# A graph network on one core: rank rows in two buffers by unit parity, bounds fetched eight at a time, node rows loaded from ScalarE's queue

## What was changed

Rank rows get two buffers for each half, chosen by the parity of the unit, in the space of the `keep` arena. SyncE may load the rank rows of a unit once L1087 of two units before has ended; it also waits until those of the unit before have landed. The eight starts of a unit are fetched in one step, and no run-time assertion stands behind them; the same holds for the tile starts on TensorE (eight for a pair, fetched ahead of L959), the last ranks on VectorE and the row starts on SyncE (two for a pair). The two ends of the inner loop of units are fetched in one step on all engines. In all SAGE rounds but round 1, ScalarE issues the load of the node rows, right after it has copied `h_t` of the unit before, and SyncE issues only that of unit 0.

```diff
+    act_loads = [r for r in sage_rounds if ROUNDS[r][1] != "norm_ln"]
...
+        ranks_in = [keep[:, s * 4 * UNIT:(s + 1) * 4 * UNIT].bitcast(F32).rearrange("p (o j f) -> p o j f", o=2, j=RPP)
+                    for s in range(2)]
...
+        def ranks_at(s, u, j):
+            if isinstance(u, int):
+                return ranks_in[s][:, u & 1, j, :]
+            return ranks_in[s][:, bass.ds(u & 1, 1), j, :].rearrange("p o f -> p (o f)")
+        def table_values(engine, t, most):
+            _, values = nc.values_load_multi_w_load_instructions(
+                t, engines=[engine], min_val=0, max_val=most,
+                skip_runtime_bounds_check_because="counts of distinct destinations, bounded by the number of edges")
+            return values
...
-                lo = eng.value_load(end[0:1, bass.ds(i, 1)], min_val=0, max_val=UNITS - 3)
-                hi = eng.value_load(end[0:1, bass.ds(i + 1, 1)], min_val=0, max_val=UNITS - 3)
+                _, (lo, hi) = nc.values_load_multi_w_load_instructions(end[0:1, bass.ds(i, 2)], engines=[eng.engine],
+                                                                       min_val=0, max_val=UNITS - 3)
...
-                def load_ranks(u, s, r=r):
-                    _, ends = nc.values_load_multi_w_load_instructions(
-                        rank_ends[0:1, bass.ds(first_window(u, s), RPP)], engines=[mybir.EngineType.SP], min_val=0, max_val=EPAD)
-                    sp.wait_ge(mm_ready[s], mm_ready.at(r, u))
-                    sp.sem_inc(sp_turn, 1)
-                    for j in range(RPP):
-                        sp.dma_start(agg_in[s][:, j, :], rank_rows[bass.ds(ends[j], P)]).then_inc(ranks_loaded[s], 16)
+                def load_ranks(u, r=r):
+                    ends = table_values(mybir.EngineType.SP, rank_ends[0:1, bass.ds(first_window(u, 0), 2 * RPP)], EPAD)
+                    for s in range(2):
+                        sp.wait_ge(mm_ready[s], mm_ready.at(r, u - 1))
+                        sp.sem_inc(sp_turn, 1)
+                        sp.wait_ge(ranks_loaded[s], ranks_loaded.at(r, u))
+                        sp.sem_inc(sp_turn, 1)
+                        for j in range(RPP):
+                            sp.dma_start(ranks_at(s, u, j), rank_rows[bass.ds(ends[s * RPP + j], P)]).then_inc(ranks_loaded[s], 16)
...
-                    if not isinstance(u, int) or u + 2 <= UNITS:
+                    if r not in act_loads and (not isinstance(u, int) or u + 2 <= UNITS):
                         load_h(u + 2)
...
                 def sage_pair(i, r=r):
+                    more = not (isinstance(i, int) and i == PAIRS - 1)
+                    if more:
+                        starts = starts_of(i + 1)
...
-                            last = pe.matmul(o_bank[s][:, j * P:(j + 1) * P], hot_node[s][:, j, :], agg_in[s][:, j, :],
+                            last = pe.matmul(o_bank[s][:, j * P:(j + 1) * P], hot_node[s][:, j, :], ranks_at(s, u, j),
...
-                def turned(u, s, r=r):
+                def turned(u, s, r=r, h_of=h_of):
...
                     act.activation(wide(h_t[s]), ht_bank[s][:], ACT.Copy).then_inc(ht_ready[s], 1)
+                    if r in act_loads and (not isinstance(u, int) or u + 1 <= UNITS):
+                        act.dma_start(flat(h_in[s]), group_dram(h_of, u + 1, s, r)).then_inc(h_loaded[s], 16)
```

More of the change, by code:

```diff
@@ L637, in write_rows @@
                 def write_rows(i, r=r):
+                    low = i * -2 + (BLOCKS - 2)
+                    starts = table_values(mybir.EngineType.SP, row_starts[0:1, bass.ds(low, 2)], P + EPAD)
                     for q in range(2):
-                        start = sp.value_load(row_starts[0:1, bass.ds(block_of(i, q, r), 1)], min_val=P, max_val=P + EPAD)
                         sp.wait_ge(y_ready[q], y_ready.at(r, i + 1))
@@ L644, in write_rows @@
                         sp.sem_inc(sp_turn, 1)
-                        sp.dma_start(rank_rows[bass.ds(start, BLOCK)].rearrange("(c p) f -> p c f", p=P),
+                        sp.dma_start(rank_rows[bass.ds(starts[1 - q], BLOCK)].rearrange("(c p) f -> p c f", p=P),
                                      y_rows[q][:]).then_inc(rows_out[q], 16)
-                def load_ranks(u, s, r=r):
-                    _, ends = nc.values_load_multi_w_load_instructions(
-                        rank_ends[0:1, bass.ds(first_window(u, s), RPP)], engines=[mybir.EngineType.SP], min_val=0, max_val=EPAD)
-                    sp.wait_ge(mm_ready[s], mm_ready.at(r, u))
-                    sp.sem_inc(sp_turn, 1)
-                    for j in range(RPP):
-                        sp.dma_start(agg_in[s][:, j, :], rank_rows[bass.ds(ends[j], P)]).then_inc(ranks_loaded[s], 16)
+                def load_ranks(u, r=r):
[7 more added lines that the diff above has]
+                            sp.dma_start(ranks_at(s, u, j), rank_rows[bass.ds(ends[s * RPP + j], P)]).then_inc(ranks_loaded[s], 16)
                 def load_h(u, r=r, h_of=h_of):
@@ L662, in unit @@
                 def unit(u, r=r, res_of=res_of, kind=kind):
+                    if kind == SAGE:
+                        load_ranks(u)
                     for s in range(2):
                         if kind == SAGE:
-                            load_ranks(u, s)
                             continue
@@ L682, in _ @@
                 load_h(0)
-                load_h(1)
+                if r not in act_loads:
+                    load_h(1)
                 schedule(sp, r, edge_pair, before_units, unit, write_rows if kind == SAGE else lambda i: None)
@@ L938, in _, with starts_of, sage_turn @@
                 kind, tail = ROUNDS[r][0:2]
[L940 to L943, removed]
+                def starts_of(i):
+                    low = i * (-2 * CPB) + (BLOCKS - 2) * CPB
+                    return table_values(mybir.EngineType.PE, tile_starts[0:1, bass.ds(low, 2 * CPB)], BLOCK - P)
+                def sage_turn(i, q, starts, r=r):
                     pe.wait_ge(run_ready[q], run_ready.at(r, i))
@@ L949, in sage_turn @@
                     for k in range(CPB):
-                        last = pe.matmul(pe_bank[q][:, bass.ds(starts[k], P)], gath[q][:, k, :], hot_rank[q][:, k, :],
+                        last = pe.matmul(pe_bank[q][:, bass.ds(starts[(1 - q) * CPB + k], P)], gath[q][:, k, :], hot_rank[q][:, k, :],
                                          start=False, stop=k == CPB - 1, skip_group_check=True)
@@ L961, in sage_pair @@
                         last.then_inc(yp_ready[q], 1)
-                    if not (isinstance(i, int) and i == PAIRS - 1):
+                    if more:
                         for q in range(2):
-                            sage_turn(i + 1, q)
+                            sage_turn(i + 1, q, starts)
                 def rows_out(i, q, r):
@@ L1119, in _ @@
                         own_rows(0, s)
+                    starts = starts_of(0)
                     for q in range(2):
-                        sage_turn(0, q)
+                        sage_turn(0, q, starts)
                 else:
@@ L1182, in _ @@
             for r in range(NR):
-                kind, tail, _, _, h_to, _, _, _ = ROUNDS[r]
+                kind, tail, h_of, _, h_to, _, _, _ = ROUNDS[r]
                 h_to_roomy = roomy[{0: "node_a", 1: "node_x", 5: "node_b", 6: "node_x"}.get(r, "node_a")]
@@ L1788, in rank_hot, with last_ranks_of, means @@
                     last.then_inc(rank_hot_ready[q], 1)
-                def means(i, q, r=r):
-                    b = block_of(i, q, r)
-                    at = dve.value_load(last_ranks[0:1, bass.ds(b, 1)], min_val=0, max_val=BLOCK - 1)
+                def last_ranks_of(i):
+                    return table_values(mybir.EngineType.DVE, last_ranks[0:1, bass.ds(i * -2 + (BLOCKS - 2), 2)], BLOCK - 1)
+                def means(i, q, lasts, r=r):
+                    b, at = block_of(i, q, r), lasts[1 - q]
                     dve.wait_ge(gt_ready[q], gt_ready.at(r, i + 1))
@@ L1814, in sage_first @@
                     node_hot(0)
+                    lasts = last_ranks_of(0)
                     for q in range(2):
-                        means(0, q)
+                        means(0, q, lasts)
                     for q in range(2):
@@ L1822, in sage_pair @@
                         return
+                    lasts = last_ranks_of(i + 1)
                     for q in range(2):
                         next_gather(i + 1, q, r)
-                        means(i + 1, q)
+                        means(i + 1, q, lasts)
                     for q in range(2):
```

## What the kernel has to compute

```python
def _sage_conv(x, src, dst, W_l, b_l, W_r, n_nodes):          # rounds 0 and 1
    agg = segment_sum(x[src], dst); cnt = segment_sum(ones, dst)
    out = agg / maximum(cnt, 1)[:, None] @ W_l + b_l + x @ W_r
    return out / maximum(norm(out, axis=-1, keepdims=True), 1e-12)
def sage_conv(h, W_l, W_r, bias):                              # rounds 2 to 5
    agg = segment_sum(h[src], dst) * inv_deg[:, None]
    return relu(agg @ W_l + h @ W_r + bias)
h = relu(_sage_conv(x, W1)); x = layernorm(x + relu(_sage_conv(h, W2)))
h = x
for i in range(4): h = sage_conv(h, Wl[i], Wr[i], b[i])
x = layernorm(x + h)
# then the attention and the transformer rounds, each with a residual and a layer norm
```

## The kernel as it stood

| | before |
|---|---|
| time, median of 3 runs | 15034.65 us (15005.68 to 15053.96) |
| profiled execution | 15015.01 us, its span 15013.3 us |
| TensorE busy | 10162.9 us, 68% of the span |
| VectorE, ScalarE, GpSimd busy | 55%, 31%, 35% |
| TensorE granted clock, mean | 0.782 of full speed |
| HBM read and written | 1407.48 MB and 826.93 MB, 149 GB/s |

### One profiled run, no edit

The page is one execution under the profiler, slowest core; times in us unless marked ns, Lnnn a source line. Parts: engine busy times, 40 slices in busy tenths (PEclk is TensorE's granted clock), DMA queues, the critical chain, the costliest instruction groups (busy, mean ns, idle before and its releaser), DMA issues. The chain is left out here.

```text
span 15013.3 us, 286915 instructions
## 1 busy us (share of the span) xinstructions
PE 10162.9 (68%) x51672; PEld 7352.5 (49%) x51673; DVE 8223.2 (55%) x25011; ACT 4580.5 (31%) x9542; POOL 5241.7 (35%) x6075
## 2 busy tenths in 40 slices
PE   2877677666667777777777777754444447888865
PEld 1222566555555665666566556643333334444444
DVE  4987555566662222222222344458888875555567
ACT  0000122244442222222222233335555542222247
POOL 0657322222213322322332222223333326666610
PEclk9998778787777888888888777766666668888876
DMA  9200445455554554555455555543333333333368
GB/s 320 103 3 2 124 149 150 139 167 170 170 165 147 161 161 146 157 156 157 150 156 161 152 173 174 175 152 119 120 120 120 120 122 110 113 118 112 110 187 269
DMA packets 2090718, 2169.80 MB, mean 145 GB/s; under 512 B 312033, under 2 KB 1419234, under 8 KB 2077614
## 3 DMA queue, kind: packets, MB, share of 16 engines
q1 hardware_dynamic: 1482726, 1280.06, 28.3%
q10 hardware_dynamic: 444844, 617.62, 11.4%
q0 software_dynamic: 163072, 271.31, 7.2%
HBM read 1407.48 MB, written 826.93 MB: 149 GB/s over the span
## 5 line engine op out<-in xcount | busy, mean ns | idle before, releaser
L1806 DVE TENSOR_TENSOR gsrc_t<-node_no,keep 128x512 f32<-128x512 f32 x1176 | 814.3, 693 | 3113.9 <-PE o_bank L1087 3100.3
L1087 PE MATMUL o_bank<-agg_in,gsrc_t 128*128 128x128 f32 x9408 | 1677.3, 335 | 1101.3 <-DMA agg_in<-rank_rows 1099.5
L756 POOL DMA_INDIRECT gath<-node_a,g_idx x1176 | 1138.7, 968 | 3188.6 <-PE edge_bank L950 2504.9
L1087 PEld LDWEIGHTS o_bank<-agg_in,gsrc_t 128*128 128x128 f32 x9408 | 1479.8, 240 | 1311.1 <-DMA agg_in<-rank_rows 658.4
L1075 PE MATMUL o_bank<-w_r,h_t 128*128 128x128 f32 x9408 | 1894.5, 364 | 0.0
L1075 PEld LDWEIGHTS o_bank<-w_r,h_t 128*128 128x128 f32 x9408 | 1615.9, 259 | 376.3 <-issue 376.3
L765 POOL DMA_INDIRECT agg<-y_rows,s_idx x784 | 863.4, 1101 | 1443.1 <-DVE s_idx L1775 1085.1
L1261 ACT ACTIVATE h_t<-ht_bank 128x512 f32<-128x512 f32 x1176 | 683.0, 594 | 2031.3 <-PE ht_bank L1065 1937.1
L756 POOL DMA_INDIRECT gath<-node_x,g_idx x784 | 782.1, 998 | 1453.1 <-PE edge_bank L950 703.5
L756 POOL DMA_INDIRECT gath<-node_b,g_idx x784 | 799.4, 1020 | 1251.9 <-PE edge_bank L950 708.9
L1797 DVE COPY run<-edge_bank 128x511 f32<-128x511 f32 x588 | 406.1, 691 | 1384.7 <-PE edge_bank L950 1383.3
(11 more groups left out here) (388 smaller groups left out, 19093.5 us busy)
## 6 DMA issues: line engine op xcount, KB each, us to landing
agg_in<-rank_rows SPq DMA_DIRECT2D x4704, 64.0 KB
node_a<-h_out ACTq DMA_DIRECT2D x784, 256.0 KB
h_in<-node_a SPq DMA_DIRECT2D x784, 256.0 KB
rank_rows<-y_rows SPq DMA_DIRECT2D x588, 256.0 KB, 2.9
node_x<-h_out ACTq DMA_DIRECT2D x394, 256.0 KB
node_b<-h_out ACTq DMA_DIRECT2D x394, 256.0 KB
agg<-zeros ACTq DMA_DIRECT2D x98, 1024.0 KB
h_in<-node_x SPq DMA_DIRECT2D x392, 256.0 KB
```

Source lines behind the costliest of these rows:

```text
L756: pool.indirect_dma_start(gath[q][:, k, :], None, h_of, bass.IndirectOffsetOnAxis(g_idx[q][:, k:k + 1], 0)).then_inc(gathered[q], 16)
L1087: last = pe.matmul(o_bank[s][:, j * P:(j + 1) * P], hot_node[s][:, j, :], agg_in[s][:, j, :], start=False, stop=j == RPP - 1, skip_group_c ...
L1806: dve.tensor_tensor(hot_node[s], node_no[:].unsqueeze(1).to_broadcast([P, RPP, P]), of.unsqueeze(2).to_broadcast([P, RPP, P]), ALU.is_equa ...
```

## Expected

TensorE, together with SyncE's queue that feeds it, was taken to set the pace in the SAGE rounds. Savings of 800 and 150 us, less 150 to 200 us back, gave about 780 us saved: 14250 us, range 13900 to 14650.

## Timing with the edit

Change in run time: -9.7%.

The changed kernel takes 13565.52 us (median of 8 runs, 13540.73 to 13587.15) beside 15022.4 us for the kernel before (median of 8 runs): a ratio of 0.9031, 95% interval 0.9017 to 0.9044, or 1457 us less. The prediction said 14250 us and a range from 13900 us, so the gain is nearly twice as large as forecast.

A forecast was written before the change was run, and what follows sets the result against it.

The forecast's parts named there:

- 8.87 us a unit: SyncE's time for one unit in the SAGE rounds, read from 5502.33 to 5511.20 us.
- half of 3.9 us of register work: On SyncE, fetching and checking starts costs 3.9 us a unit; the change takes perhaps half of it off.
- 0.92 us of loads: SyncE's cost of two node loads in a unit, which the change takes off its queue.
- I count 75% of the 1100 us: TensorE's wait for rank rows before L1087 in all six rounds, 1100 us, shrinks by 75%: 800 us less.
- It lets it run a unit ahead, so latency is hidden too.: SyncE can load rank rows a unit ahead, hiding latency; counted within the 800 us, no size of its own.
- The clock: TensorE's granted clock, 0.81, may rise a little as the gaps close; nothing was added for it.
- What was given back: Parity addresses, ScalarE's added issuing, pair-boundary waits for written rows, and VectorE and ScalarE bounds: 150 to 200 us back.
- The way to the slower side: Parity register work costs SyncE and TensorE about 1 us for each of 588 units: near 15400 us; slower, chance 0.03.
- TensorE's fetches ahead: Fetching ahead on TensorE gives some 0.5 us for each of 294 pairs, 150 us less.

## Afterwards

### Why the gain was nearly twice the forecast

The forecast was 14250 us, some 780 us less, and the kernel took 13566 us, 1457 us less.

**The main cause of the gain.** In the SAGE rounds the pace is set mainly by SyncE's instruction queue, a serial program of fetches, checks, addresses and DMA issues, and the change made it shorter and cut its tie to TensorE. Over the three rounds that end in a relu its own time fell from 3348 to 2424 us and its waits rose from 625 to 844 us; the rounds fell from 3973 to 3268 us. Two edits made to the kernel before, run-time checks off SyncE's rank starts and node loads moved to ScalarE's queue, brought 1242 us of the 1457 us, with one buffer, with four starts fetched at a time and with all other fetches as they were. SyncE's time in the three rounds, in us, each rounded, where own time is the stretch less the waits ("checks" are those of SyncE's rank starts, "loads" the node loads of five rounds):

| kernel | own time | waits | the three rounds |
|---|---|---|---|
| before | 3348 | 625 | 3973 |
| before, checks off | 2781 | 1027 | 3808 |
| before, loads moved | 2974 | 721 | 3695 |
| before, both | 2422 | 928 | 3350 |
| changed | 2424 | 844 | 3268 |
| changed, checks put back | 2966 | 752 | 3718 |
| changed, loads put back | 2711 | 1162 | 3872 |

So own time is not the whole of the pace. With the checks off and the loads still on SyncE, 567 us of own time were saved in these rounds and 402 us came back as waits, most of it for rows that TensorE turns; once the loads had left the queue too, the rounds followed.

**What the prediction had right.** It read from one stretch that SyncE needs 8.87 us a unit, and it put the saving at half of 3.9 us of register work and 0.92 us of loads, 2.9 us a unit. The traces give about 924 us for 294 units, 3.1 us a unit. The direction held. One row it read too widely: from the first issue at 5511.20 us to 5515.99 us TensorE did not wait all the time, but worked until it had 1.88 us of waiting left, as the row itself says.

**The step that failed.** "I count 75% of the 1100 us": the saving of the queue was turned into time by way of TensorE's wait for rank rows, as if the most that a faster SyncE can give back is the idle time that carries its name. TensorE's wait for rank rows fell by 364 us while the kernel fell by 1457 us. What it left out is the rest of TensorE's time: its other idle time, which fell by some 340 us, and its busy time, which fell by 768 us. What a us taken off the queue is worth depends on what the queue is tied to: some 1235 us of checks put back alone in the changed kernel cost 895 us, 0.72 us for each, and the same checks taken off alone in the kernel before, with the loads still in the queue, gave 574 us, 0.46 us for each. As an estimate after the fact: the prediction's own 1.95 us for 588 units and 0.92 us for 490, times 0.72, make some 1150 us less, about 13870 us. That is far nearer, and still some 300 us short.

**The node loads were worth more than their time.** The prediction counted 0.92 us a unit for them. Moved alone in the kernel before they gave 631 us, and put back alone in the changed kernel they cost 1086 us, where their queue time is about 600 us (moving them cut SyncE's own time by 374 us in 294 units, 1.27 us a unit, and there are 490). Ahead of each load SyncE waits for TensorE's turning of the rows ahead; with the loads put back that wait is 889 us, in the changed kernel 42 us. It ties the queue that feeds TensorE to TensorE's own progress. That this circle is the reason for the surplus is read from the rows of the waits; no run had the loads' time without their wait.

**"It lets it run a unit ahead, so latency is hidden too."** So said the prediction of the second buffer for rank rows. It isn't so. With a single buffer again and the rest as changed, the kernel took 13527 us beside 13566 us, no slower. In the kernel before SyncE had waited for that buffer 1.0 us in three rounds: it was never early enough to be stopped by it. With the single buffer in the changed kernel it did wait, 281 us in all rounds, and even that cost nothing.

**The clock.** The prediction added nothing for it, and TensorE's busy time fell by 768 us with the same instructions; in the three rounds it is 364 of the 705 us. The granted clock rose from 0.81 to 0.83 of full speed to 0.89 to 0.90 in the three rounds, in which TensorE was busy 79% of the time where it had been 74%. Putting only SyncE's checks back took it to 0.86 in the first of them, and TensorE's busy time in that round from 860 to 909 us. So here the clock is not a cause apart: it fell when work was given to SyncE alone. How much of each gain comes by way of it was not isolated, and a term of zero was too low if any of it does.

**What was given back.** The prediction set 150 to 200 us for pair boundaries and bounds of other engines. SyncE's two waits for written rank rows alone rose from 950 to 1404 us over the run. The round where VectorE is busy 1056 us fell only from 1553 to 1473 us, and it is the one whose node loads stayed on SyncE.

**The way to the slower side.** Parity addresses were to cost 1 us a unit. On SyncE they raised the address work ahead of an issue from 42 to 64 ns, 0.2 us for the eight of a unit, and without them, on SyncE and TensorE, the kernel took 13527 us beside 13566 us.

**TensorE's fetches ahead.** The prediction gave them 150 us. They are among the parts that the kernel with the two edits (13761 us) lacks beside the full change (13566 us), so they are worth 195 us at most unless another of these parts costs time. The idle time that went is larger: ahead of the first turn of a unit some 346 us, ahead of the first matmul of an edge block 177 us, against 63 us new ahead of the product with W_l. TensorE's wait for rank rows rose at the same time from 475 to 735 us. So more than half of the idle time that went came back as waiting for SyncE.

**What stays open.** The last 195 us, between the kernel with the two edits and the full change, weren't divided among TensorE's, VectorE's and SyncE's other fetches and the second buffer, for which SyncE waited 501 us in the kernel with the two edits. Nor is it settled why, with the loads on SyncE and no checks, the kernel with all other parts of the change (14652 us) is slower than the one with none of them (14440 us).

The Trainium skill, Trainium Kernel Development and Optimization, section Key Constraints, says that issuing DMAs from several engines "only saves the sequencer's issue time". The run with the loads moved alone agrees that there is something to save, 631 us, and the run with them put back shows that a wait that leaves the queue with them counts too. The same skill, Perfetto Trace Analysis, section Optimizing DMA Performance, knows a queue as the limit by a track that is solid with DMA slices. By that rule this case would be missed: in the kernel before SyncE's DMA issues of all kinds fill 2361 us of the 8472 us of the SAGE rounds and its waits 1471 us, and the rest is fetches, checks, addresses and branches with the gaps between them.

### What to carry to other kernels

Work out for each queue its own time, the stretch less its waits, before looking at the idle rows of the busy engines: a serial issuing queue with fetches from tables can set the pace while the page shows no engine full. Price a saving on such a queue by its own time a unit, times the units, and not by the idle row that names its transfers; then ask which wait of the queue will grow in its place, since here a us of checks was worth 0.46 us in one kernel and 0.72 us in another. Before adding a buffer, look whether the producer has ever waited for it; and keep waits for the consumer out of the queue that feeds it.

### What the runs showed of the hardware

A run-time check of one fetched value costs SyncE's queue 0.25 to 0.26 us (147 and 18 ns for its two instructions, and the gaps), where issuing a DMA took 333 ns. A fetch of eight words took 526 ns and one of four 302 ns, so fetching eight at once saves only 78 ns of 604. An issue whose address in the on-chip memory is also computed took 342 ns beside 333 ns. TensorE's granted clock differed by round, 0.74 to 0.83 in the SAGE rounds before and 0.79 to 0.90 after, and fell from 0.89 to 0.86 in round 2 when work was added to SyncE alone.
